# Attention scores as fp32 products in 32 by 64 tiles over four PSUM banks, and a reordered step

## The edit

- Scores: the high and low parts of queries and keys are gone, with the ScalarE and GpSimd work that made them. Queries and keys stay fp32, are transposed as fp32 (two and one transposes in place of four and two), and the scores are sixteen fp32 products, each of 32 rows (one group) by 64 output partitions (one batch) with 128 moving columns, each group into its own bank of a four-bank tile `A`. The two block copies of the keys are made by ScalarE with a per-partition factor of 0 or 1.
- PSUM: `A` (four banks) also takes the q and k transposes, the values and the down projection; `B[0]` both probability transposes and the reciprocals; `B[1]` the inner transposes and the output projection; the second norm's transposes go to `U[0]`.
- Order on TensorE: the scores of both halves, first inner transposes, second probability transposes, both up pieces; keys are transposed with the queries. On VectorE the second low part of the inner activations (`inner_lo(d, 1)`) and `gated(u, 1)` come ahead of the first sum of probabilities. On ScalarE `tanh(u, 1)` comes between the exponentials, and the high part of the second norm behind `tanh(u, 3)`.

```diff
...
@@ -129,10 +128,9 @@
         AT_lo = sb("AT_lo", [P, FC, P], F32R)
-        SB = [bank("SB0"), bank("SB1")]
-        T = [bank(f"T{n}") for n in range(3)]
+        A = stack.enter_context(nc.psum_tensor("A", [P, NG, 512], F32))
+        B = [bank("B0"), bank("B1")]
         U = [bank("U0"), bank("U1")]
-        PV = bank("PV")
         x_first = sem("x_first")
...
@@ -336,50 +331,46 @@
             def q_both(p):
-                pe.wait_ge(xs_hi, p + 1)
-                pe.wait_ge(xs_lo, p + 1)
-                for c in range(4):
-                    mm = pe.transpose(T[2][:, c * P:(c + 1) * P].bitcast(F32R),
-                                      XS[:, c, :, :, :].rearrange("p g s d -> p (g s d)"), ident_r[:, :])
+                pe.wait_ge(xn1_ready, p + 1)
+                for hp in range(2):
+                    mm = pe.transpose(A[:, 1, hp * P:(hp + 1) * P], xn1[:, hp, :, :].rearrange("p g c -> p (g c)"),
+                                      ident[:, :])
                 mm.then_inc(q_t, 1)
...
                 pe.wait_ge(cs_ready, p + 1)
-                for part in range(2):
-                    m = pe.transpose(T[1][:, part * P:(part + 1) * P].bitcast(F32R),
-                                     CS[:, part, :, :, :].rearrange("p g s d -> p (g s d)"), ident_r[:, :])
-                m.then_inc(k_t, 1)
-            def score_half(p, b):
-                o = SB[b][:, :].rearrange("p (g hp k) -> p hp g k", g=NG, hp=2)
+                pe.transpose(A[:, 1, 2 * P:3 * P], CS[:, :, :, :].rearrange("p g a d -> p (g a d)"),
+                             ident[:, :]).then_inc(k_t, 1)
+            def score_tiles(p):
                 for hp in range(2):
-                    for part in range(2):
-                        m = pe.matmul(o[:, hp, :, :], QT[:, b, hp, :, :].rearrange("p a t -> p (a t)"),
-                                      KT[:, part, b, :, :].rearrange("p g k -> p (g k)"), start=(part == 0), stop=(part == 1))
+                    for g in range(NG):
+                        rows = slice(32 * g, 32 * g + 32)
+                        for b in range(2):
+                            o = A[64 * b:64 * b + 64, g, hp * P:(hp + 1) * P].rearrange("p (a k) -> p a k", a=2)
+                            m = pe.matmul(o, QT[rows, hp, b, :], KT[rows, :, b, :], start=True, stop=True)
                 m.then_inc(scores, 1)
...
                 pe.wait_ge(probs, 2 * p + b + 1)
-                if b == 0 and (not isinstance(p, int) or p > 0):
+                if b == 1:
+                    pe.wait_ge(pt_ready, 2 * p + 1)
+                elif not isinstance(p, int) or p > 0:
                     pe.wait_ge(rt_ready, p)
-                tb = T[2 * b]
                 for g in range(NG):
-                    m = pe.transpose(tb[:, g * P:(g + 1) * P], PR[:, b, g * P:(g + 1) * P], ident[:, :])
+                    m = pe.transpose(B[0][:, g * P:(g + 1) * P], PR[:, b, g * P:(g + 1) * P], ident[:, :])
                 m.then_inc(p_t, 1)
-            def values(p, b):
-                pe.wait_ge(pt_ready, 2 * p + b + 1)
-                if b == 0:
-                    pe.wait_ge(v_in, 64 * p + 64)
-                    if first(p, 0):
-                        pe.wait_ge(prep_lo, NGU)
-                    if not isinstance(p, int) or p > 0:
-                        pe.wait_ge(x1_ready, p)
-                for g in range(NG):
-                    m = pe.matmul(PV[32 * g:32 * g + 32, b * P:(b + 1) * P], VB[:, b, g, :, :].rearrange("p h d -> p (h d)"),
-                                  PT[:, b, g * P:(g + 1) * P], start=True, stop=True)
+            def values(p):
+                pe.wait_ge(pt_ready, 2 * p + 2)
+                pe.wait_ge(v_in, 64 * p + 64)
+                for b in range(2):
+                    for g in range(NG):
+                        o = A[32 * g:32 * g + 32, 0, 0:D].rearrange("p (hp b t) -> p b hp t", hp=2, b=2)[:, b, :, :]
+                        m = pe.matmul(o, VB[:, b, g, :, :].rearrange("p h d -> p (h d)"), PT[:, g // 2, g % 2, :, b, :],
+                                      start=True, stop=True)
                 m.then_inc(pv_done, 1)
...
...
@@ -451,18 +442,18 @@
                 if s is not None:
-                    pe.wait_ge(qt_ready, s + 1)
                     pe.wait_ge(kt_ready, s + 1)
-                    score_half(s, 0)
+                    if not isinstance(s, int) or s > 0:
+                        pe.wait_ge(sub_ready, 2 * s)
                     if not isinstance(s, int) or s >= 5:
                         pe.wait_ge(final, s - 4)
-                    score_half(s, 1)
+                    score_tiles(s)
                 prepare(prep[0])
                 if d is not None:
+                    if m is not None:
+                        pe.wait_ge(x1_ready, m + 1)
                     inner_t(d, 0)
                 if v is not None:
-                    if u is not None:
-                        pe.wait_ge(x2_lo, u + 1)
                     probs_t(v, 1)
...
@@ -472,15 +463,18 @@
                     pe.wait_ge(rb_ready, v + 1)
-                    pe.wait_ge(pt_ready, 2 * v + 1)
-                    for b in range(2):
-                        mm = pe.transpose(T[0][:, b * P:(b + 1) * P], RB[:, b, :, :].rearrange("p h d -> p (h d)"), ident[:, :])
+                    pe.wait_ge(pt_ready, 2 * v + 2)
+                    for hp in range(2):
+                        mm = pe.transpose(B[0][:, hp * P:(hp + 1) * P], RB[:, hp, :, :].rearrange("p h d -> p (h d)"), ident[:, :])
                     mm.then_inc(r_t, 1)
-                    values(v, 0)
-                    values(v, 1)
+                if s is not None:
+                    pe.wait_ge(sub_ready, 2 * s + 1)
+                if v is not None:
+                    values(v)
                 prepare(prep[1])
...
                     q_both(nxt)
+                    k_both(nxt)
                 if d is not None:
...
@@ -489,31 +483,31 @@
                     down_half(d, 1)
-                if nxt is not None:
-                    if d is not None:
-                        pe.wait_ge(a_lo, 2 * d + 2)
-                    k_both(nxt)
                 if u is not None:
...
                     pe.wait_ge(xn2_ready, m + 1)
-                    if nxt is not None:
-                        pe.wait_ge(qt_ready, nxt + 1)
+                    if u is not None:
+                        pe.wait_ge(au_ready, 4 * u + 3)
+                    if first(m, 0):
+                        pe.wait_ge(prep_lo, NU)
                     for k in range(KC):
-                        mm = pe.transpose(T[2][:, k * P:(k + 1) * P], xn2[:, k * P:(k + 1) * P], ident[:, :])
+                        mm = pe.transpose(U[0][:, k * P:(k + 1) * P], xn2[:, k * P:(k + 1) * P], ident[:, :])
                     mm.then_inc(x2_t, 1)
...
                     if first(v, 0):
-                        pe.wait_ge(prep_lo, 2)
-                    acc = PV[:, 0:D]
+                        pe.wait_ge(prep_lo, NGU)
+                    if d is not None:
+                        pe.wait_ge(a_lo, 2 * d + 2)
+                    acc = B[1][:, 0:D]
                     for h2 in range(2):
...
                 prepare(prep[2])
-            pe.wait_ge(identr_ready, 1)
+            pe.wait_ge(ident_ready, 1)
             q_both(0)
...
@@ -530,24 +524,15 @@
             act.dma_start(MGI[:, :], merge_groups.rearrange("(a e) -> a e", a=1).to_broadcast([P, E])).then_inc(router_in, 16)
-            def xs_part_hi(p):
-                act.wait_ge(xn1_ready, p + 1)
-                act.activation(XS[:, :, :, 0, :].rearrange("p h g d -> p g h d"),
-                               xn1[:, :].rearrange("p (g h d) -> p g h d", g=NG, h=4), ACT.Copy).then_inc(xs_hi, 1)
             def q_evac(p):
-                act.wait_ge(q_t, p + 1)
-                for b in range(2):
-                    m = act.activation(QT[:, b, :, :, :].rearrange("p hp a t -> p a hp t"),
-                                       T[2][:, :].rearrange("p (a hp b t) -> p b a hp t", a=2, hp=2, b=2)[:, b, :, :, :], ACT.Copy)
-                m.then_inc(qt_ready, 1)
+                act.wait_ge(k_t, p + 1)
+                act.activation(QT[:, :, :, :].rearrange("p hp b t -> p (hp b t)"), A[:, 1, 0:D], ACT.Copy).then_inc(qt_ready, 1)
             def k_evac(p):
-                act.wait_ge(k_t, p + 1)
-                for g in range(NG):
-                    rows = slice(32 * g, 32 * g + 32)
-                    m = act.activation(KT[rows, :, :, g, :].rearrange("p s b k -> p (s b) k"),
-                                       T[1][rows, 0:2 * P].rearrange("p (a k) -> p a k", k=KEYS), ACT.Copy)
+                for a in range(2):
+                    m = act.activation(KT[:, a, :, :].rearrange("p b k -> p (b k)"), A[:, 1, D:D + P], ACT.Copy,
+                                       scale=own[:, a:a + 1])
                 m.then_inc(kt_ready, 1)
...
@@ -556,17 +541,20 @@
                 act.wait_ge(p_t, 2 * p + b + 1)
```

(156 more changed lines are left out.)

## The program it belongs to

```python
# x: (64, 64, 256) fp32, ctx: (64, 64, 64) fp32
def xattn(q, k, v, Wc, bc):           # 16 heads of 16, in 4 groups that share keys and values
    qh = q.reshape(b, s, 4, 4, 16).transpose(0, 2, 3, 1, 4)
    kh = k.reshape(b, s, 4, 16).transpose(0, 2, 1, 3)
    vh = v.reshape(b, s, 4, 16).transpose(0, 2, 1, 3)
    probs = softmax(einsum('bghsd,bgtd->bghst', qh, kh) / sqrt(16))
    out = einsum('bghst,bgtd->bghsd', probs, vh)
    return out.transpose(0, 3, 1, 2, 4).reshape(b, s, 256) @ Wc.T + bc

def ffn(h, gate_weight, gate_up, down, merge_groups, dominant):
    probs = softmax(h @ gate_weight.T)                    # 32 experts
    top_val, top_idx = top_k(probs, 8); top_val /= sum(top_val)
    w_tg = einsum('tk,tkg->tg', top_val, one_hot(merge_groups[top_idx], 8))
    gate, up = split(einsum('th,goh->tgo', h, gate_up[dominant]), 2)
    y = einsum('tgi,ghi->tgh', silu(gate) * up, down[dominant])
    return einsum('tg,tgh->th', w_tg, y)

x = x + xattn(layernorm(x), ctx, ctx, Wc, bc)
x = x + ffn(layernorm(x), gate_weight, gate_up, down, merge_groups, dominant)
```

## Baseline

| | before |
|---|---|
| time, median of 3 runs | 422.02 us (421.26 to 422.88) |
| profiled execution: its time / its span | 422.48 us / 420.7 us |
| PE (TensorE matmul) busy | 391.2 us (93%) |
| PEld (TensorE weight load) busy | 360.1 us (86%) |
| DVE (VectorE) busy | 345.3 us (82%) |
| ACT (ScalarE) busy | 281.6 us (67%) |
| POOL (GpSimd) busy | 264.4 us (63%) |
| PE / DVE / ACT / POOL busy from 200 to 300 us | 98.80 / 87.51 / 72.76 / 67.29 us |
| granted TensorE clock, mean / from 50 to 360 us | 0.979 / 1.00 |

### Its profile

One profiled execution on the slowest core, in us unless ns is written; L12 is line 12 of the kernel. 1 busy time (PEld: TensorE's weight loads), 2 busy tenths in 40 slices (PEclk: granted clock), 3 DMA queues, 4 the chain that ended last, 5 costly groups with the idle time before them and its releaser, 6 DMA issues.

```text
span 420.7 us, 11448 instructions
## 1 busy us (share of the span) xinstructions
PE 391.2 (93%) x3058; PEld 360.1 (86%) x3058; DVE 345.3 (82%) x1140; ACT 281.6 (67%) x786; POOL 264.4 (63%) x402
## 2 busy tenths in 40 slices
PE   0577999999999999999999999999999999999995
PEld 0466989989989989899889999998899899999994
DVE  3787898888888988888889888888889888887662
ACT  3566667766777677767777777667776777665431
POOL 4424476777666676776666767766666767755453
PEclk9888899999999999999999999999999999999998
DMA  8711011111111111111111111111111100111000
GB/s 190 161 24 34 13 21 33 31 34 34 34 22 20 33 33 31 33 34 34 34 19 22 34 31 31 34 34 34 20 21 34 32 18 20 20 20 21 13 14 25
DMA packets 54867, 14.56 MB, mean 35 GB/s; under 512 B 44962, under 2 KB 54850, under 8 KB 54850
## 3 DMA queue, kind: packets, MB, share of 16 engines
q1 hardware_dynamic: 52130, 13.65, 15.1%
q10 hardware_dynamic: 2720, 0.71, 0.8%
HBM read 10.14 MB, written 4.19 MB: 34 GB/s over the span
## 4 chain that ended last, share of the span: by engine, by line
PE 41%; DVE 34%; issue 14%; ACT 3%; DVEq 3%; POOL 2%; ACTq 1%; POOLq 0%
DVE SM L664 7%; PE PV L511 7%; DVE st L629 5%; PE SB L413 5%; PE U L395 5%; PE U L397 4%; DVE pden L669 4%; PE U L396 4%; PE SB L414 3%; PE SB L415 3%; DVE AT_lo L689 3%; DVE xn L739 2%; DVE AU L683 2%; PE SB L359 2%; DVE mx L658 2%
## 5 line engine op out<-in xcount | busy, mean ns | idle before, releaser
L395 PE MATMUL U<-WU_hi,X_hi 128*128 128x384 f32 (+1 forms) x256 | 91.8, 359 | 0.0
L397 PE MATMUL U<-WU_hi,X_lo 128*128 128x384 f32 (+1 forms) x256 | 87.3, 341 | 0.0
L396 PE MATMUL U<-WU_lo,X_hi 128*128 128x384 f32 (+1 forms) x256 | 86.9, 339 | 0.0
L818 POOL TENSOR_TENSOR rs<-ag,half 128x1 f32<-128x1 f32 x64 | 35.2, 551 | 74.4 <-DVE ag L636 74.4
L855 POOL TENSOR_TENSOR GW<-GT,WG 128x384 f32<-128x384 f32 x64 | 52.9, 826 | 31.2 <-DVE WG L783 29.7
L859 POOL TENSOR_TENSOR AW<-AU,GW 128x384 f32<-128x384 f32 x64 | 64.4, 1007 | 6.2
L549 ACT ACTIVATE KT<-T 32x256 fp32r<-32x256 f32 x128 | 48.0, 375 | 28.5 <-PE T L349 27.4
L563 ACT ACTIVATE GT<-U 128x192 f32<-128x192 f32 x128 | 41.7, 326 | 31.9 <-PE U L397 29.0
L413 PE MATMUL SB<-DN_hi,AT_hi 128*128 128x256 f32 x192 | 59.8, 311 | 3.5 <-DVE AT_lo L689 1.2
L414 PE MATMUL SB<-DN_lo,AT_hi 128*128 128x256 f32 x192 | 54.3, 283 | 0.0
L415 PE MATMUL SB<-DN_hi,AT_lo 128*128 128x256 f32 x192 | 54.2, 282 | 0.0
(11 more groups left out here) (86 smaller groups left out, 995.1 us busy)
## 6 DMA issues: line engine op xcount, KB each, us to landing
out<-X SPq DMA_DIRECT2D x32, 128.0 KB, 1.7
X<-in_x SPq DMA_DIRECT2D x28, 128.0 KB, 2.1
VB<-in_ctx SPq DMA_DIRECT2D x128, 16.0 KB, 2.1
GU_raw<-in_L_ffn_gate_up_proj SPq DMA_DIRECT2D x8, 192.0 KB, 4.4
CTX<-in_ctx SPq DMA_DIRECT2D x28, 32.0 KB, 1.9
DN_raw<-in_L_ffn_down_proj SPq DMA_DIRECT2D x8, 96.0 KB, 2.6
X<-in_x ACTq DMA_DIRECT2D x1, 256.0 KB, 2.9
WC_raw<-in_L_xattn_Wc ACTq DMA_DIRECT2D x4, 64.0 KB, 4.4
```

What stands on the lines that cost most here:

```text
L395: pe.matmul(o, X2_hi[:, k, :], WU_hi[:, k, cols], start=(k == 0), stop=False)
L396: pe.matmul(o, X2_hi[:, k, :], WU_lo[:, k, cols], start=False, stop=False)
L397: m = pe.matmul(o, X2_lo[:, k, :], WU_hi[:, k, cols], start=False, stop=(k == KC - 1))
```

## On the chip

Change in run time: +1.2%.

The kernel became slower: 426.74 us median (425.72 to 427.18, 4 runs) against 421.64 us (421.24 to 422.88, 4 runs), ratio 1.0118 (95% interval 1.0098 to 1.0138). Forecast were 412 us and a range of 403 to 421.

The account below looks back on a forecast made before the run. VectorE was taken to bound the loop: 8.73 + 1.2 + 1.71 = 11.64 us per step, a gain of 0.3. Some 30 steps give 9 us, the start about 1 more: 412 us, between 403 and 421.

Parts of the forecast that it names:

- VectorE needs 8.73 us from the score maximum to the third gate, as before.: On VectorE, from the score maximum to the end of the third gate: 8.73 us per step, with all its work kept.
- From the third gate to X_lo 1.2 us.: Behind the third gate, the second norm's transposes, high part and hand-overs: 1.2 us per step, where 1.50 lay before.
- From X_lo to the next maximum 1.71 us, as before.: On VectorE, from X_lo to the next score maximum: 1.71 us per step, unchanged.
- The three pieces: Parts of the loop step on VectorE's path: 8.73 + 1.2 + 1.71 = 11.64 us, a gain of 0.3 us.
- VectorE decides, TensorE could come down by 0.9 us.: In the loop, VectorE sets the step at 11.64 us; TensorE alone could go down by about 0.9, to 11.0.
- The terms of the 0.9 us: On TensorE per step: scores save 0.2 us, three transposes fewer about 0.25, the ended wait for AT_lo 0.48.
- The scores cost 0.8 us, saving 0.2.: On TensorE, the 16 fp32 score products, as 32 records, take 0.8 us against 1.04, saving 0.2 per step.
- The way to a slower kernel.: Scores hardly overlapping (1.5 us or more), single probability bank, late norm high part: 0.2 us per step, 428 us; chance 0.11.
- Start and end.: Outside the loop's steps, the lighter start gives about 1 us more.

## Afterwards

### Why the prediction was wrong

**Main cause of the outcome.** Forecast were 412 us, measured 426.7, against 421.6 before. Two parts of the change, each harmless or better alone, close a ring. In VectorE's queue the second low part of the inner activations (AT_lo, 0.55 us) moved ahead of the router's selection `sel`. GpSimd's masking (0.81 us), which starts at `sel`, had been covered by that AT_lo; now VectorE stands idle for it, 0.52 us per step, and the third gate, further on in the queue, ends late. The second norm's transposes moved to the PSUM bank that this gate reads, so TensorE waits 0.83 us for the gate, with the output projection queued behind; the residual add that needs the projection is the third operation behind the gate in VectorE's own queue, ahead of the next score maximum. Measured on the kernel before (ratios to it): the new order alone 0.979, the bank alone 1.000, both 1.013; the whole change 1.012. In the changed kernel, undoing either link was enough: the sum behind GpSimd's masking (`wsum`) one place later in VectorE's queue gave 411.9 us, AT_lo back in its old place 416.2 us, another bank for the transposes 404.5 us, where the whole change took 426.7.

**"VectorE needs 8.73 us from the score maximum to the third gate, as before."** This step failed. VectorE kept all its work (busy 345.3 us before, 346.2 after) but not its order, and the piece took 9.25 us. The new order was counted as a gain for TensorE alone, the end of its wait for AT_lo; what the moved operation had covered was not looked up. The trace of before had it: GpSimd's masking starts 0.27 us after `sel` and ends at 229.04, AT_lo and the operation behind it (`ON`) fill VectorE's time until then, and `wsum` follows with no idle time:

```profile
227.97 0.18 DVE L759 SCALAR_TENSOR_TENSOR sel<-rest,EX 128x32 f32<-128x32 f32 x1
...
228.19 0.51 DVE L689 TENSOR_TENSOR AT_lo<-T,AT_hi 128x384 fp32r<-128x384 f32 x1
228.24 0.80 POOL L866 TENSOR_TENSOR selg<-MASK,sel 128x288 f32<-128x288 f32 x1 [0.73 <-DVE sel L759]
...
229.07 0.46 DVE L773 TENSOR_REDUCE wsum<-selg 128x9 f32<-128x288 f32 x1
```

**"From the third gate to X_lo 1.2 us."** The mechanism was right, transposes, high part and low part in series behind the gate, and the size was too large: 0.95 us. It gave 0.25 us of the loss back.

**"From X_lo to the next maximum 1.71 us, as before."** It failed too, at 1.91 us. The transposes were taken to hold only X_lo. The output projection comes behind them in TensorE's queue, so they held it too (it started at 231.53, 0.28 us after them), and the residual add started 0.56 us behind X_lo and not 0.34. With the transposes in a free bank it was 0.34 again, and the step 11.32 us. The three pieces together made 12.11 us per step and not 11.64.

The last two errors, -0.25 and +0.20 us, nearly cancel, so the missed wait is almost the whole difference. With `wsum` one place later the pieces were 8.80, 0.95 and 1.91, the step 11.66 us, and the kernel took 411.9 us. That this is nearly the forecast 412 is in part luck, for two of its three terms were still off.

**"VectorE decides, TensorE could come down by 0.9 us."** That TensorE's own work would not set the step was right: it stood idle for 0.83 us at the gate. But from the gate on the ring runs through TensorE and ScalarE too, and not through VectorE alone. The terms of the 0.9 us came out about right: 0.18 us less around the scores, 0.20 less for the transposes of queries and keys (0.30 us in place of 0.37 and 0.13), and the wait for AT_lo (0.47 us) is gone. In the kernel before with only the new order and the bank, TensorE waited 0.35 us for the gate; in the changed kernel, with less to do, it waited 0.83.

The Trainium skill, "Perfetto Trace Analysis", section "Matmuls", advises to rotate independent groups of matmuls through different PSUM banks, so that the reading of one overlaps the next; the runs agree where the bank's last reader was late, with 404.5 us in another bank against 426.7 us in U[0], and show no cost (1.000) where it was early.

**"The scores cost 0.8 us, saving 0.2."** The 32 records took 0.63 us against 1.04, but the stretch from the first probability transposes to the second, with the scores and the inner transposes in it, went from 1.72 to 1.54 us only (232.25 to 233.97 before, 232.39 to 233.93 after), 0.18 us. The first probability transposes took 0.53 us of it and not 0.35, the inner transposes 0.38 and not 0.33. The forecast net is about what was measured, though the scores themselves were cheaper than forecast. It did not reach the time as long as TensorE waited for the gate. With the transposes in another bank the changed kernel took 404.5 us, where the kernel before with the new order alone took 412.7. The lighter TensorE fits that gain, but the two kernels differ in all the rest of the change, and no run separates its parts.

**The way to a slower kernel.** It was named with a chance of 0.11 for any slowdown and with 428 us, close to the measured time, but for another reason: score tiles that hardly overlap, the single probability bank and the late high part of the norm. The kernel before with only the new order and the bank, and with none of these three, took 427.9 us. That its number was near is luck.

**Start and end.** A gain of 1 us was put on the start; 2.5 us were gained up to the first steps of the loop, and 1.1 us were lost in the tail. The granted clock in the first 25 us was 0.86 before and 1.00 after, and no run shows how much of the 2.5 us is the lighter start itself.

### What to carry to other kernels

When an operation moves in an in-order queue, look at what the next operations of that queue wait for, and whether the moved one had been covering it: here 0.55 us moved ahead uncovered 0.52 us. When a PSUM bank gets a new writer, compare the times at which its last reader ends and the writer is reached, in the kernel as it will be with all other parts of the change: the same bank was free at 0.4 us of slack, and cost 3.7% (412.7 to 427.9 us) once the reader was 0.5 us late. Then ask what else stands behind the writer in its queue.

### What the hardware showed beyond that

Narrow fp32 products overlap well: 32 records of 32 rows by 64 outputs with 128 columns held TensorE for 0.63 us, 0.020 us each, while one record lasts 0.28 us by the profile, and four transposes of 128 by 128 with as many columns took 0.35 us (232.25 to 232.60 before), 0.09 us each; the 16 records of 128 by 32 of the values took 0.58 us (225.07 to 225.65), 0.036 us each. The granted clock was 1.00 in this stretch. The Trainium skill, "TensorEngine Tiling (Array Packing)", section "Tiling Modes", says that different tiles can load weights and multiply in parallel; the trace agrees.

The changed kernel's waits, 200 to 300 us (total, times, longest), have idle times of the weight loads that end on no semaphore ("issue"):

```profile
PEld A L336 <- issue: 1.8, 9, 0.2
PEld A L372 <- issue: 1.5, 9, 0.2
PEld B L397 <- issue: 1.4, 8, 0.2
PEld A L353 <- issue: 1.3, 8, 0.2
```

These are the first weight loads of the values (L372), of what follows them (L336), of the scores (L353) and of what follows those (L397): four idle times of 0.16 to 0.2 us per step, each at a change of shape, where the kernel before had two, at the values. The Trainium skill, "TensorEngine Tiling (Array Packing)", section "Tiling Modes", says that a change of tiling mode drains TensorE, which fits these places; no run isolates it. The idle time of 0.17 us ahead of the scores is most of the 0.23 us by which the stretch around them grew, so that of 0.41 us saved in the scores 0.18 was left. The one behind the scores lies within their 0.63 us.
